# Row maxima of the attention taken two at a time: one VectorE reduction over a pair of PSUM banks

**Profiler page.** How to read it: one execution, slowest core, us unless ns; L and a number is a source line. 1 busy time by engine, 2 the same in 40 slices (tenths; PEclk the granted TensorE clock), 3 DMA queues, 4 the chain that set the end, 5 groups by cost and what they waited for, 6 DMA issues and landing times. The chain is left out here.

```text
span 295.1 us, 5052 instructions; the slowest of 8 cores (291.0 to 295.1 us)
## 1 busy us (share of the span) xinstructions
PE 211.1 (72%) x1947; PEld 129.0 (44%) x1947; DVE 232.2 (79%) x476; ACT 164.5 (56%) x240; POOL 133.8 (45%) x100
## 2 busy tenths in 40 slices
PE   0000224985498587988988796789898989988885
PEld 0000113331135233555655565344587866654461
DVE  0799988799994678999999989748686366786674
ACT  0046666679373369979989595130797544331330
POOL 0064555139575334996879788000007997000000
PEclk9999999999969779879999999599999999999999
DMA  6799999100000981242332400000499100000003
GB/s 135 232 370 279 300 304 320 77 1 2 0 0 6 282 296 62 74 142 74 91 127 74 143 10 1 2 0 2 123 315 343 76 2 2 0 1 2 0 0 144
DMA packets 12664, 32.58 MB, mean 110 GB/s; under 512 B 5216, under 2 KB 5344, under 8 KB 12000
## 3 DMA queue, kind: packets, MB, share of 16 engines
q1 hardware_dynamic: 12640, 32.25, 34.9%
HBM read 31.18 MB, written 1.05 MB: 109 GB/s over the span
## 5 line engine op out<-in xcount | busy, mean ns | idle before, releaser
L1029 POOL TENSOR_TENSOR a_lo<-a_pt 128x512 f16<-128x512 f32 x41 | 51.6, 1276 | 23.6 <-ACT a_pt L972 23.5
L972 ACT ACTIVATE a_pt<-a_psS,cst 128x512 f32<-128x512 f32 x64 | 41.8, 682 | 9.9 <-PE a_psS L864 9.6
L1048 DVE TENSOR_REDUCE a_nm<-a_psM 128x1 f16<-128x512 f32 x60 | 39.2, 683 | 4.3 <-PE a_psM L836 4.2
L836 PE MATMUL a_psM<-a_st 96*128 96x512 f16 x60 | 24.2, 414 | 7.3 <-DVE a_nm L1048 7.3
L877 PE MATMUL a_psO<-heads,a_pt 128*128 128x33 f16 x256 | 26.0, 181 | 4.0 <-DVE xt L1060 3.9
L864 PE MATMUL a_psS<-a_st 97*128 97x512 f16 x64 | 25.8, 403 | 3.1 <-ACT a_pt L972 2.0
L1499 POOL TENSOR_SCALAR b_raw<-b_raw 128x1024 f32<-128x1024 f32 x8 | 8.5, 1066 | 38.7 <-ACT Wo L1463 38.7
L877 PEld LDWEIGHTS a_psO<-heads,a_pt 128*128 128x128 bf16 x256 | 22.1, 98 | 8.8 <-DVE a_lo L1052 3.6
L879 PE MATMUL a_psO<-heads,a_lo 128*128 128x33 f16 x256 | 25.6, 179 | 0.0
L878 PE MATMUL a_psO<-heads,a_pt 128*128 128x32 f16 x256 | 25.6, 179 | 0.0
L1052 DVE TENSOR_TENSOR a_lo<-a_pt 128x512 f16<-128x512 f32 x23 | 25.2, 1104 | 0.0
(11 more groups left out here) (252 smaller groups left out, 635.7 us busy)
## 6 DMA issues: line engine op xcount, KB each, us to landing
p_raw_q<-wqT SPq DMA_DIRECT2D x8, 512.0 KB, 16.4
a_raw<-woT SPq DMA_DIRECT2D x8, 512.0 KB, 3.5
b_raw<-wout SPq DMA_DIRECT2D x8, 512.0 KB, 9.7
xt<-x SPq DMA_DIRECT2D x4, 512.0 KB, 9.1
p_nat_o<-wo_nat SPq DMA_DIRECT2D x4, 512.0 KB, 19.6
Wo<-wo_nat SPq DMA_DIRECT2D x4, 512.0 KB, 17.7
a_raw<-wq SPq DMA_DIRECT2D x4, 512.0 KB, 3.7
b_raw<-wq SPq DMA_DIRECT2D x4, 512.0 KB, 8.3
```

Of the source, the lines that this page charges most:

```text
L836: pe.matmul(bank[:], st[0:96, g % ST_RING, 1 + pr, t * P:(t + 1) * P], st[0:96, g % ST_RING, 0, :], start=True, stop=True).then_inc(m_full, 1)
L972: act.activation(pt[:, h % 3, c, :], psS[step % 2][:], ACT.Exp, scale=cst[:, 0:1]).then_inc(s_free, 1)
L1029: ins = pool.tensor_tensor(lo[:, h % 3, c, :], pt[:, h % 3, c, :], pt_hi[h % 3][:, c, :], ALU.subtract)
L1048: dve.tensor_reduce(nm[:, g % 2, t, pr:pr + 1], bank_of(w)[0][:], AX.X, ALU.max, negate=True).then_inc(m_free, 1)
```

**Starting point.**

- time, median of 3 runs: 298.14 us (297.37 to 298.31)
- profiled execution: 296.99 us, span of the slowest core 295.1 us
- spans of the 8 cores: 291.0 to 295.1 us
- busy, whole span: PE 211.1, DVE 232.2, ACT 164.5, POOL 133.8 us
- row maxima (DVE, L1048): 60 recorded, 39.2 us, mean 683 ns
- idle of DVE just before them: 4.3 us, of which 4.2 ended by the matmul of L836
- idle of PE just before the row matmuls (L836): 7.3 us, all ended by the reduction of L1048

**Computes.**

```python
q = _rope(_bitlinear(normed, Wq) split into 32 heads of 32)
k = _rope(_bitlinear(normed, Wk) split into 8 heads of 32)
scores = jnp.einsum('bgrqd,bgkd->bgrqk', qg, k) * scale      # 512 keys
attn = jax.nn.softmax(scores, axis=-1)
out = jnp.einsum('bgrqk,bgkd->bgrqd', attn, v)
return _bitlinear(out, Wo)
```

**Modification.** The banks `psM`, `psS` and `psO` become three tiles of two banks. Row tiles 2k and 2k+1 are written to the two banks of one tile, and only the second matmul signals. One reduction over 128x2x512 gives two maxima and frees both banks. The first four pairs rotate over the three tiles; all later pairs use `psM` alone. `rows_at` now gives rows in twos: one pair in each of steps 0 to 3, none in step 4, and then a pair in every odd step. The output projection keeps its two alternating banks, and its waits count pairs.

```diff
 def rows_at(step):
     def before(step):
-        return min(FIRST + 2 * step, EARLY + step, STEPS)
+        return min(FIRST + 2 * step, (EARLY + step) // 2 * 2, STEPS)
     return range(before(step), before(step + 1))
...
-        psM = [pb(f"psM{i}", [P, S]) for i in range(2)]
-        psS = [pb(f"psS{i}", [P, S]) for i in range(2)]
+        psM, psS, psO = (pb(n, [P, 2, S]) for n in ("psM", "psS", "psO"))
         psC = pb("psC", [P, S])
-        psO = [pb(f"psO{i}", [P, S]) for i in range(2)]
-        first_banks = psM + psO + psS
+        first_banks = [psM, psO, psS]
...
-        def bank_of(w):
+        def banks_of(two):
             n = len(first_banks)
-            return (first_banks[w % n], n) if w < PER_G else (psM[w % 2], 2)
+            return first_banks[two % n] if two < PER_G // 2 else psM
...
             def rows(w):
                 g, pr, t = w // PER_G, w // NT % PAIRS, w % NT
+                two, i = divmod(w, 2)
                 pe.wait_ge(t_free, t_place["stack", g, pr] + 1)
-                bank, ring = bank_of(w)
-                ring_wait(pe, m_free, w, ring)
-                pe.matmul(bank[:], st[0:96, ...], st[0:96, ...],
-                          start=True, stop=True).then_inc(m_full, 1)
+                if i == 0 and two >= PER_G // 2:
+                    pe.wait_ge(m_free, two)
+                elif i == 0 and two >= len(first_banks):
+                    pe.wait_ge(m_free, two - len(first_banks) + 1)
+                mm = pe.matmul(banks_of(two)[:, i], st[0:96, ...], st[0:96, ...],
+                               start=True, stop=True)
+                if i == 1:
+                    mm.then_inc(m_full, 1)
...
-            def maxima(w):
+            def maxima(two):
+                w = 2 * two
                 g, pr, t = w // PER_G, w // NT % PAIRS, w % NT
-                dve.wait_ge(m_full, w + 1)
-                dve.tensor_reduce(nm[:, g % 2, t, pr:pr + 1], bank_of(w)[0][:], AX.X, ALU.max, negate=True).then_inc(m_free, 1)
+                dve.wait_ge(m_full, two + 1)
+                dve.tensor_reduce(nm[:, g % 2, t:t + 2, pr], banks_of(two)[:], AX.X, ALU.max, negate=True).then_inc(m_free, 1)
...
             for step in range(STEPS):
-                for w in rows_at(step):
-                    maxima(w)
+                for two in range(rows_at(step).start // 2, rows_at(step).stop // 2):
+                    maxima(two)
```

More of the change, by code:

```diff
@@ L46 @@
 STEPS = HP * NT
+TWOS = STEPS // 2
 class Chain:
@@ L125, in keep_warm @@
     for _ in range(num):
-        pe.matmul(bank[:], lhs, rhs, start=True, stop=True)
+        pe.matmul(bank, lhs, rhs, start=True, stop=True)
 WARM_QUERIES, WARM_OUT, WARM_NORM = 20, 10, 24
@@ L312, in _ @@
             pe.wait_ge(p_free, 1)
-            keep_warm(pe, WARM_QUERIES, psP[0], Wt[:, 0, 0:P], Wt[:, 0, 0:S])
+            keep_warm(pe, WARM_QUERIES, psP[0][:], Wt[:, 0, 0:P], Wt[:, 0, 0:S])
             pe.wait_ge(p_free, NT)
@@ L326, in _ @@
             pe.wait_ge(cos_done, 1)
-            keep_warm(pe, WARM_PROJECT[0], psP[0], Wt[:, 0, 0:P], Wt[:, 0, 0:S])
+            keep_warm(pe, WARM_PROJECT[0], psP[0][:], Wt[:, 0, 0:P], Wt[:, 0, 0:S])
             pe.wait_ge(spaced_o, 1)
             total(TOTAL_O, [wsum[:, WO, j:j + 1] for j in range(ROWS_O)], [(summed[WO], j + 1) for j in range(ROWS_O)])
-            keep_warm(pe, WARM_PROJECT[1], psP[0], Wt[:, 0, 0:P], Wt[:, 0, 0:S])
+            keep_warm(pe, WARM_PROJECT[1], psP[0][:], Wt[:, 0, 0:P], Wt[:, 0, 0:S])
         @block.scalar
@@ L724, in attend @@
         psT = pb("psT", [P, 2 * S], F16)
-        psM = [pb(f"psM{i}", [P, S]) for i in range(2)]
-        psS = [pb(f"psS{i}", [P, S]) for i in range(2)]
+        psM, psS, psO = (pb(n, [P, 2, S]) for n in ("psM", "psS", "psO"))
         psC = pb("psC", [P, S])
-        psO = [pb(f"psO{i}", [P, S]) for i in range(2)]
-        first_banks = psM + psO + psS
-        O = [bank[:, 0:NT * (DH + 1)].rearrange("p (t c) -> p t c", t=NT) for bank in psO]
+        first_banks = [psM, psO, psS]
+        O = [psO[:, i, 0:NT * (DH + 1)].rearrange("p (t c) -> p t c", t=NT) for i in range(2)]
         fixed = sem("fixed")
@@ L762, in attend @@
         rounds = [i for i, (n, _, _) in enumerate(pieces) if n == "woT"]
-        def bank_of(w):
+        def banks_of(two):
             n = len(first_banks)
-            return (first_banks[w % n], n) if w < PER_G else (psM[w % 2], 2)
-        assert [bank_of(PER_G - 2 + i)[0] for i in range(2)] == psM
+            return first_banks[two % n] if two < PER_G // 2 else psM
+        assert banks_of(PER_G // 2 - 1) is psM
         def pieces_at(step):
@@ L832, in rows @@
                 g, pr, t = w // PER_G, w // NT % PAIRS, w % NT
+                two, i = divmod(w, 2)
                 pe.wait_ge(t_free, t_place["stack", g, pr] + 1)
-                bank, ring = bank_of(w)
-                ring_wait(pe, m_free, w, ring)
-                pe.matmul(bank[:], st[0:96, g % ST_RING, 1 + pr, t * P:(t + 1) * P], st[0:96, g % ST_RING, 0, :],
-                          start=True, stop=True).then_inc(m_full, 1)
+                if i == 0 and two >= PER_G // 2:
+                    pe.wait_ge(m_free, two)
+                elif i == 0 and two >= len(first_banks):
+                    pe.wait_ge(m_free, two - len(first_banks) + 1)
+                mm = pe.matmul(banks_of(two)[:, i], st[0:96, g % ST_RING, 1 + pr, t * P:(t + 1) * P], st[0:96, g % ST_RING, 0, :],
+                               start=True, stop=True)
+                if i == 1:
+                    mm.then_inc(m_full, 1)
             def max_rows(g):
-                pe.wait_ge(m_free, PER_G * (g + 1))
+                pe.wait_ge(m_free, PER_G // 2 * (g + 1))
                 bank = t_bank("max", g)
@@ L863, in scores @@
                 ring_wait(pe, s_free, step, 2)
-                pe.matmul(psS[step % 2][:], st[0:97, g % ST_RING, 0, c * P:(c + 1) * P], st[0:97, g % ST_RING, 1 + pr, :],
+                pe.matmul(psS[:, step % 2], st[0:97, g % ST_RING, 0, c * P:(c + 1) * P], st[0:97, g % ST_RING, 1 + pr, :],
                           start=True, stop=True).then_inc(s_full, 1)
@@ L927, in _ @@
                     weigh(h, t)
-            keep_warm(pe, WARM_OUT, psS[0], st[0:96, 0, 0, 0:P], st[0:96, 0, 0, :])
+            keep_warm(pe, WARM_OUT, psS[:, 0], st[0:96, 0, 0, 0:P], st[0:96, 0, 0, :])
             def transpose_out(t):
@@ L940, in _ @@
                 for n in range(2):
-                    use = STEPS + 2 * t + n
-                    ring_wait(pe, m_free, use, 2)
+                    use = 2 * t + n
+                    pe.wait_ge(m_free, TWOS + max(use - 1, 0))
                     for k in range(KC):
-                        mm = pe.matmul(psM[use % 2][:], oT[:, t, k, :], Wo[:, k * D + n * S:k * D + (n + 1) * S], start=(k == 0), stop=(k == KC - 1))
+                        mm = pe.matmul(psM[:, use % 2], oT[:, t, k, :], Wo[:, k * D + n * S:k * D + (n + 1) * S], start=(k == 0), stop=(k == KC - 1))
                     mm.then_inc(m_full, 1)
@@ L947, in _ @@
                         transpose_out(1)
-            keep_warm(pe, WARM_NORM, psS[0], st[0:96, 0, 0, 0:P], st[0:96, 0, 0, :])
+            keep_warm(pe, WARM_NORM, psS[:, 0], st[0:96, 0, 0, 0:P], st[0:96, 0, 0, :])
         @block.scalar
@@ L971, in exps @@
                 act.wait_ge(s_full, step + 1)
-                act.activation(pt[:, h % 3, c, :], psS[step % 2][:], ACT.Exp, scale=cst[:, 0:1]).then_inc(s_free, 1)
+                act.activation(pt[:, h % 3, c, :], psS[:, step % 2], ACT.Exp, scale=cst[:, 0:1]).then_inc(s_free, 1)
             def split_high(i):
@@ L1072, in clip_piece @@
                 dve.tensor_scalar(w, w, MAGIC + 1, MAGIC - 1, ALU.min, ALU.max).then_inc(clipped, 1)
-            for w in range(PER_G):
-                maxima(w)
-            for w in range(PER_G, FIRST):
-                maxima(w)
+            for two in range(FIRST // 2):
+                maxima(two)
             dve.wait_ge(mask_in, 16)
@@ L1117, in add_residual @@
             def add_residual(t, n):
-                use = STEPS + 2 * t + n
+                use = 2 * t + n
                 half = xt[:, t, n * S:(n + 1) * S]
-                dve.wait_ge(m_full, use + 1)
-                dve.scalar_tensor_tensor(half, psM[use % 2][:], osx[:, t:t + 1], half, ALU.mult, ALU.add).then_inc(m_free, 1)
+                dve.wait_ge(m_full, TWOS + use + 1)
+                dve.scalar_tensor_tensor(half, psM[:, use % 2], osx[:, t:t + 1], half, ALU.mult, ALU.add).then_inc(m_free, 1)
             for t in range(QT):
@@ L1125, in _ @@
                     add_residual(t, n)
-                    dve.wait_ge(m_free, STEPS + 2 * t + n + 1)
+                    dve.wait_ge(m_free, TWOS + 2 * t + n + 1)
                     half_stats(dve, ch, norm["bn"][:, t, :], xt[:, t, :], n)
@@ L1386, in fill @@
             def fill(num):
```

(2 more changed lines are left out.)

**Predicted.** VectorE was taken to bound the kernel from 120 to 168 us, with ScalarE as tight from 112 to 120 us. Minus 1.6, plus 2.0, plus 1.4, a little taken up, gave plus 1.4 us: 299.5 us, range 296.6 to 302.2 us.

**After the run.** Run time went up by 2.1%.

The kernel after takes 304.47 us (median of 4 runs, 303.81 to 310.67), beside 298.19 us of the kernel before on the same chip: 6.3 us slower, a ratio of 1.021 (95% interval 1.018 to 1.024). In the run of 310.67 us one die stood at a lower clock than the other, and no comparison uses it. The profiled execution has a span of 302.8 us on the slowest core.

The account below looks back on a forecast made before the run.

Parts of the forecast that it names:

- The saving of the merged instruction: At each pair's reduction, one merged instruction holds VectorE about 0.07 us less: at most 2.2 us, of which 1.6 us counted.
- The early wait: In steps 1 to 3 VectorE idles about 0.65 us between pairs while TensorE refills both banks: about 2 us added.
- Slack near 113 us: VectorE's idle time near 113 us takes up a little of the added time; no separate size given.
- The later pairs: After the early steps, refills that no other VectorE work covers leave 0.3 to 0.4 us open, about 1.4 us in all.

**Why the prediction had the direction right and the size wrong.**

The prediction was 299.5 us, in a range of 296.6 to 302.2 us, against 298.14 us of before; measured were 304.47 us, a loss of 6.3 us where 1.4 us was forecast.

**The main cause.** With one tile of two banks, TensorE may not fill while VectorE reduces. In the first steps of the loop VectorE has nothing else to do, so the two engines take turns: a pair took 2.42 us (1.23 us of reduction, 1.19 us of waiting) where two single reductions had taken some 1.2 us. Letting the five early pairs alternate between two tiles, with the merged reductions and everything else kept, brought the loss from 6.3 to 1.6 us; putting only this wait into the kernel before cost 3.3 us of the slowest core's time, and 5.5 us of the loop, from the first exponential to the last, in the median of the eight cores (79.0 to 84.4 us; the whole change: 86.3 us). Both are shown by runs.

**The saving of the merged instruction: held, and was counted too low.** The prediction gave it 0.07 us a pair, at most 2.2 us, and counted 1.6 us of it. Its estimate of 0.53 us for 512 more elements came out as 0.54 us (1221 less 683 ns). Merged reductions followed each other every 1.12 to 1.14 us instead of 1.20 us, and going back to two instructions under the same signals raised the loss from 6.3 to 8.6 us and lengthened the loop by 2.5 us (88.8 against 86.3 us). So it saved 0.7 to 0.9 us more than was counted, which makes the miss of the other terms larger than that of the sum.

**The early wait: right in kind, mis-sized.** This is the step that failed most. The prediction took the refill, the filling of both banks by two row matmuls, as 0.73 us, from a row of before, and counted three waits of 0.65 us, 2.0 us in all. There were four early waits, of 1.06, 1.20, 1.19 and 1.19 us, and then 1.74 us before the next pair; the score matmul of step 4 came 3.8 us later than in the kernel before. The row of 0.73 us came from a stretch where the clock was just rising. The two fills ahead of it, in the trace of before (core 1), had taken 1.06 us each, and the clock read 0.50 from 102 to 106 us and 1.00 from 108 us on:

```profile
103.43 1.06 PE L836 MATMUL a_psM<-a_st 96*128 96x512 f16 x2
...
105.32 1.06 PE L836 MATMUL a_psM<-a_st 96*128 96x512 f16 x2
...
106.00:108.00 2.00, 2.00 (x9) 0.61 (x7) 1.79 (x3) 1.74 (x3) 0.32 (x1) 0.74 0.92 303
```

The clock had thus fallen in both kernels. What the change did is to keep it down: it was 0.50 from 104 to 128 us, where the kernel before had read 0.81, 0.83 and 0.93 in the windows of 8 us. With the early wait alone in the kernel before it stayed at 0.50 to 112 us on all eight cores; with two tiles for the early pairs it was 1.00 by 108 us on all eight. A refill in the early steps at that level took 1.01 us: the first of its two matmuls lasts 0.58 us, the second starts 0.38 us behind it and lasts 0.63 us. At the full clock, with idle matmuls in the gaps, the refill took 0.59 us and the wait was 0.78 us, close to the 0.7 us that the prediction had; the loop was then 2.0 us shorter (84.3 against 86.3 us), and that is the clock's share of the loss as far as this run tells it. The Trainium skill, "TensorE: Matmul & The Clock Gate", section "Wait — 56ns, not 53.3ns?", gives 426.7 and 215.7 ns from one 512-column matmul to the next at the lower and the full clock. The traces agree: two row matmuls last 1.06 us at 0.50 and 0.59 us at 1.00, and less the last one's 0.63 and 0.38 us that leaves 0.43 and 0.21 us. Only where TensorE had stood idle just before a refill at 0.50 was the distance shorter, the 0.38 us above. The wait can't simply be dropped: the Trainium skill's "PSUM — Partial Sum Buffer", section "PSUM bank collisions raise a hardware error", has it that two engines must not be in the same part of a bank at once; no run here tried that.

**Slack near 113 us: there was none.** The prediction let VectorE's idle time there take up a little. But scores and exponentials stand behind the fills in TensorE's program, so they moved with them, and the lag, by which a score matmul starts later than in the kernel before, grew from 3.8 us at step 4 of the 64 to 6.2 us at step 12 and 7.0 us at step 16. Only then, near 130 us, was some of it taken up: at step 20 it was 5.4 us.

**The later pairs: one term put at nothing.** The prediction gave them 1.4 us of waits that no other work of VectorE covers, against 1.3 us saved. Measured, the lag grew by 2.0 us from step 20 to step 63, 5.4 to 7.4 us. The prediction had put the order of the steps at nothing, without a word on it. But giving the rows out in twos, with single banks and single reductions, cost 1.8 us by itself (298.61 against 296.80 us). With two tiles for the early pairs the whole change came to nearly the same, 1.6 us, which suggests that behind step 4 the saving and the single tile's waits about cancel; no run has the later waits alone. Why the twos cost that stays open: in their trace VectorE's idle time before the reductions is 5.7 us instead of 4.3 us (medians of the eight cores), and it wasn't taken apart. Moving the later pairs to the even steps, with two tiles for the early ones, made it worse, 4.0 us instead of 1.6 us over the kernel before.

**The sum.** 3.3 us for the early wait, measured alone, and 1.8 us for the order of the steps, also alone, are 5.1 us (in the loop, by medians, 5.5 and 2.0 us). They are to be set against the loss without the saving of the merged instruction, 8.6 us (9.8 us in the loop), and not against the 6.3 us that are left with it. So 3.5 us (some 2.4 us) belong to neither alone: the waits of the later pairs for the one tile, and what the parts do to each other. In the kernel after the clock stayed at 0.50 to 128 us; with the early wait alone it was 0.71 in the window from 112 to 120 us. That the two parts lengthen each other's slow stretch fits this, but no run separates it from the later waits.

**What to carry to other kernels.**

Merging two instructions into one also merges their buffers: before doing it, count how many such buffers remain, and if one, add fill and use in the stretch where the consumer has no other work. Read the refill's price from rows at the clock that the changed kernel will have there, and ask whether the new wait itself keeps it down. If the merged instruction is wanted, give it a second tile where it runs back to back: here three pairs in banks that stood free took back three quarters of the loss.

**What the runs showed that was not expected.**

The granted clock stayed low for long although TensorE was busy most of the time. On all eight cores it had fallen to 0.50 by 102 us in the kernel before too, but there it was back at 1.00 between 103 and 107 us. On the slowest core after, it fell to 0.50 near 98 us, and then read 0.50 in each window up to 128 us; the last of them, and the one in which it rose:

```profile
116.00:120.00 4.00, 3.32 (x22) 1.50 (x20) 2.82 (x4) 3.62 (x6) 2.05 (x3) 0.50 0.00 0
120.00:124.00 4.00, 3.71 (x34) 1.59 (x34) 4.00 (x5) 3.20 (x4) 3.65 (x3) 0.50 0.43 131
124.00:128.00 4.00, 4.00 (x53) 2.65 (x51) 3.39 (x4) 3.11 (x5) 2.64 (x3) 0.50 0.13 20
128.00:132.00 4.00, 3.74 (x62) 2.52 (x59) 3.96 (x6) 3.78 (x6) 2.45 (x3) 0.89 0.32 116
```

TensorE was busy for 3.32 to 4.00 of every 4 us in these windows (at half clock the same matmuls also last longer). Earlier in the stretch, from 108 to 112 us, this core's was busy for 2.19 us. All eight cores of the kernel after read 0.50 in every window from 102 to 124 us, and the clock rose on them between 127 and 130 us. Two idle matmuls ahead of the row matmuls in each of the first five steps brought the clock back to 1.00 by 105 us on all eight, over 20 us earlier, and shortened the loop by 2 us, though the clock then fell once more near 128 us.
